# Unread TensorE products at the turn between image groups and round the first state outputs

## The edit

A helper idle_on is new. It multiplies by the averaging matrix into a given bank; nobody reads the result. The call of idle_products ahead of states_out(0) goes from 14 to 21 products, two products go in after each of states_out(0) and states_out(1), and in every round but the last four products go in after the last turn_out and three more after the wait for ScalarE's last copy.

```diff
+                def idle_on(b, n):
+
+                    for _ in range(n):
+                        mm(PS[:, b, 0:HW], avg, piece(xn, 0), start=True, stop=True)
+
...
                 pe.wait_ge(s_dset, 10)
-                idle_products(0, 14)
+                idle_products(0, 21)
                 states_out(0)
+                idle_products(3, 2)
                 states_out(1)
+                idle_products(3, 2)
                 centred(1, h2, 0)
...
                 turn_out(1, 1)
+                if r + 1 < ROUNDS:
+                    pe.wait_ge(s_tg.sem, s_tg.at(r, N))
+                    idle_on(3, 4)
                 pe.wait_ge(s_oe.sem, s_oe.at(r, 4))
+                if r + 1 < ROUNDS:
+                    idle_on(3, 3)
```

## The program it belongs to

```python
h = _L0_tok_ref(x, ...)                      # 2x2 convolution, one attention, output projection
h = h + _L0_attn_ref(_layernorm(h), ...)     # linear recurrence over the tokens with a complex state
h = h + _L0_ffn_ref(_layernorm(h), ...)      # attention with rotary positions, then 8 experts, top 2

# the state layer
B_elems = x.astype(jnp.complex64) @ B_norm.T
_, inner_states = jax.lax.associative_scan(_binop, (L_elems, B_elems), axis=1)
return (inner_states @ C.T).real

# the expert layer
for e in range(NE):
    hh = jax.nn.silu(flat @ w1[e].T) * (flat @ w3[e].T)
    out = out + weights[:, e:e + 1] * (hh @ w2[e].T)
```

## The kernel as it stood

| What | Before |
|---|---|
| median of three executions (lowest to highest) | 941.82 us (938.75 to 944.19) |
| profiled execution, its own time | 943.35 us |
| profiled execution, span | 941.6 us |
| TensorE (PE) busy | 854.6 us, 91% |
| VectorE (DVE) busy | 761.8 us, 81% |
| ScalarE (ACT) busy | 519.6 us, 55% |
| GpSimd (POOL) busy | 225.0 us, 24% |
| mean granted TensorE clock | 0.956 of full |

### Its profile

How to read it: one execution, slowest core, us unless ns; L and a number is a source line. 1 busy time by engine, 2 the same in 40 slices (tenths; PEclk the granted TensorE clock), 3 DMA queues, 4 the chain that set the end, 5 groups by cost and what they waited for, 6 DMA issues and landing times. The chain is left out here.

```text
span 941.6 us, 16121 instructions
## 1 busy us (share of the span) xinstructions
PE 854.6 (91%) x5390; PEld 614.3 (65%) x5390; DVE 761.8 (81%) x1728; ACT 519.6 (55%) x1630; POOL 225.0 (24%) x257
## 2 busy tenths in 40 slices
PE   3988997999998998899989899889998989988998
PEld 2665555877755655688766565568876656566876
DVE  7768876999678886799956988789996789768986
ACT  5734776544481686544447168754445527854444
POOL 8135101222106400122200640012230262002222
PEclk9998999999998999799989899989999989988999
DMA  5000000000100000000010000000000000000000
GB/s 193 2 1 0 1 1 1 1 2 14 39 1 1 0 1 1 0 2 1 14 39 2 1 0 1 1 1 2 9 6 13 2 1 1 1 1 1 1 14 13
DMA packets 11601, 9.09 MB, mean 10 GB/s; under 512 B 9856, under 2 KB 10112, under 8 KB 11520
## 3 DMA queue, kind: packets, MB, share of 16 engines
q1 hardware_dynamic: 11520, 8.08, 3.1%
HBM read 5.72 MB, written 2.36 MB: 9 GB/s over the span
## 5 line engine op out<-in xcount | busy, mean ns | idle before, releaser
L720 ACT ACTIVATE sg<-PS 128x384 f32<-128x384 f32 x264 | 129.3, 491 | 168.1 <-PE PS L1543 164.3
L1114 DVE TENSOR_TENSOR tg<-sg,PS 128x384 f32<-128x384 f32 x264 | 143.3, 548 | 25.2 <-ACT sg L720 21.5
L528 POOL TENSOR_TENSOR km<-tg,km 128x384 f32<-128x384 f32 x88 | 89.1, 1012 | 259.5 <-DVE tg L1114 259.5
L1123 DVE TENSOR_TENSOR km<-tg,km 128x384 f32<-128x384 f32 x176 | 120.5, 685 | 5.9
L1542 PE MATMUL PS<-xs,w1h 128*128 128x384 f32 x264 | 103.8, 393 | 10.2 <-ACT sg L720 10.2
L1557 PE MATMUL PS<-km,w2t 128*64 128x192 f32 x1056 | 105.3, 335 | 2.5 <-DVE km L1123 2.5
L672 ACT ACTIVATE t<-PS,ex 128x128 f32<-128x128 f32 x256 | 90.7, 383 | 20.2 <-DVE ex L994 11.2
L1546 PE MATMUL PS<-xs,w3h 128*128 128x384 f32 x264 | 94.8, 359 | 1.6 <-DVE tg L1114 1.6
L1543 PE MATMUL PS<-xs,w1l 128*128 128x384 f32 x264 | 91.6, 347 | 0.0
L1547 PE MATMUL PS<-xs,w3l 128*128 128x384 f32 x264 | 91.3, 346 | 0.0
L1557 PEld LDWEIGHTS PS<-km,w2t 128*64 128x64 f32 x1056 | 68.0, 136 | 31.5 <-issue 20.5
(11 more groups left out here) (202 smaller groups left out, 1875.5 us busy)
## 6 DMA issues: line engine op xcount, KB each, us to landing
img<-in_x_dram SPq DMA_DIRECT2D x8, 288.0 KB, 3.8
out_dram<-ot SPq DMA_DIRECT2D x16, 144.0 KB, 2.5
km<-in_up_dram SPq DMA_DIRECT2D x2, 704.0 KB, 8.2
wt<-in_small_dram SPq DMA_DIRECT2D x1, 704.0 KB, 6.7
cst<-in_consts_dram SPq DMA_DIRECT2D x1, 544.0 KB, 5.2
w2t<-in_down_dram SPq DMA_DIRECT2D x1, 352.0 KB, 9.3
km<-in_small_dram SPq DMA_DIRECT2D x1, 192.0 KB, 5.3
km<-in_experts_dram SPq DMA_DIRECT2D x1, 64.0 KB, 6.4
```

The costliest lines, as they stand in the source:

```text
L528: nc.gpsimd.tensor_tensor(hh[:, n % HH], tg[:, n % 3], wbs[:, c % 2], ALU.mult).then_inc(s_hp.sem, 1)
L720: A(sg[:, n % 2], PS[:, n % 2, 0:CW], ACT.Silu).then_inc(s_sg.sem, 1)
L1114: V.tensor_tensor(tg[:, n % 3], sg[:, n % 2], PS[:, 2 + n % 2, 0:CW], ALU.mult).then_inc(s_tg.sem, 1)
L1123: V.tensor_tensor(hh[:, n % HH], tg[:, n % 3], wbs[:, c % 2], ALU.mult).then_inc(s_hd.sem, 1)
```

## A guess before measuring

TensorE was taken to be on the path at the turns, VectorE to set the pace in the state stage. 941.8 + 8.5 (turns) - 2.5 (clock) - 1 (state stage) = 946.8 us, with 941.5 to 950 us 8 times in 10.

## Timing with the edit

Change in run time: +0.65%.

The changed kernel takes 948.81 us (median of nine executions, 946.65 to 949.67); the kernel before took 942.87 us beside it (nine executions, 938.75 to 944.19). The ratio is 1.0065 with a 95% interval of 1.0049 to 1.0081: the change makes the kernel slower by 4.6 to 7.6 us. The profiled execution took 947.21 us, its span is 945.4 us against 941.6 us.

What follows compares the result with a forecast made beforehand.

Steps and rivals of the forecast that it cites:

- The turn costs 8.5 us: Turns between rounds: seven unread products take 3.4 us, cover a 0.58 us wait, push 2.8 us; 8.5 us over three.
- Holding the clock at the turn gives back 2 to 3 us: Turns: unread products prevent the clock fall seen at one of three; 3 us back, perhaps 2 in a median execution.
- The state products hold the clock and bring next to nothing: State stage: products fill 3.14 us idle, clock near full; VectorE sets the pace, at most 0.3 us a round, 1 in all.
- The way to the faster side: Turns and later drops: most executions lose clock everywhere, 9 and 6 us come back, 935 us; faster by over 0.5%: 0.12.

## Looking back

### Why the prediction was right, and which of its terms were off

The main cause of the outcome: seven unread products, 3.4 us of work, stand at each of three turns on a path on which only about 0.7 us could be filled. They put 2.66 us into each turn, 8.0 us in all. With the turn products alone the kernel took 948.7 us against 942.73 us before, the whole loss; with the state products alone it took 942.11 us, no difference that can be measured; with the turn products doubled it took 959.22 us. The forecast of 946.8 us against the measured 948.81 us was right in its main step, the price of the turn; behind the small return stood another course of events than the one predicted, and that its size fitted is in part luck.

- **The turn costs 8.5 us.** Predicted as 3.4 us of products less the wait of 0.58 us, three times. Measured 8.0 us. The step held, and the term was 0.5 us too big: the space between the last outputs' turning and the images' turning was 1.00 us from start to start, and the first unread product starts 0.26 us into it, so 0.74 us was free, not the listed 0.58 us.
- **Holding the clock at the turn gives back 2 to 3 us.** The turn did keep the clock, in all nine turns traced with unread products, against four of six without; these are few turns. The amount fits too: 8.0 us added and 6.0 us measured with the turn products alone leave 2.0 us, though the interval of that measurement allows 0.6 to 4.4 us. But the path to it was not the one predicted, which took a fall avoided at the turn as 3 us won and had no term for a fall elsewhere in its place. With turn products the clock fell at the end of the first attention in all nine traced rounds behind a turn, 42.6 to 42.7 us from the turned images to the state stage. Without them the six such rounds took 39.8 us three times, where the clock held, 41.5 us once, where it fell for a shorter time at the same place, and 44.5 and 42.8 us where the turn had lost it. So a kept turn won 1.9 us against the one lost turn and 0.2 us against the other, and lost 2.8 us against a round that had held the clock throughout. A round that had held it throughout paid later: its second attention took 62.4 to 62.7 us, that of every other round, in all five traces, 59.2 to 59.5 us. Between the traces before and after, net of the 2.66 us at the turn, the round whose turn had lost the clock gained 2.3 us and the two that had kept it gained nothing. How the chip places its falls is not shown by these runs. The Trainium skill, "TensorE: Matmul & The Clock Gate", section "What's actually happening", states that the gate follows how busy the engine has recently been, on a rhythm that does not restart with the kernel. The traces agree with it in so far as the projections of the first round, the same instructions at the same 20 us, took 6.83 us in one execution and 5.66 us in the other.
- **The state products hold the clock and bring next to nothing.** The granted clock there rose from 0.58 to 1.00, and the idle 3.14 us are gone. The stretch from first state output to first query product shrank by 0.1 us in the rounds where it took 9.5 and by 0.4 to 0.5 us where it took 9.9, some 1 us over four rounds, the predicted sum, though up to 0.5 us in a round for which 0.3 us had been the bound. The seven more products ahead of it ended 0.1 us late (0.26 us predicted), so 0.7 us is left of it. VectorE sets the pace: busy in all of 4.00 us of the stretch, and TensorE waits 1.18 us for it afterwards. The gain itself is too small to be seen in the times: with these products alone the ratio was 0.9994, interval 0.9967 to 1.0021.
- **The way to the faster side.** It supposed that most executions lose the clock at every turn, and that holding it there would save the later falls as well. The traces without turn products lost two of six turns, and with turn products the fall ahead of the state stage came in every round behind a turn. The later falls were moved, not saved wholesale.

The time came out 2 us above the predicted 946.8 us, and the medians split that as follows, each part smaller than the spread of the executions: the kernel before was 1.1 us slower when measured again (942.87 for 941.82 us), the state products' 1 us did not show in the times (948.81 us with them, 948.7 us without), and the return at the turn was 0.5 us smaller; the turn's own term, 0.5 us too big, made up for the last.

### What to carry to other kernels

Unread products that keep the clock are free only while the engine would have waited. Count the idle time up to the next product that anyone waits for, and fill no more than that: here seven products took 3.4 us where about 0.7 us was free, to guard against a fall of some 3 us that came at two of six turns. Whether the one product that fits would have kept the clock was not run. And before filling a gap for the clock's sake, ask who ends the stretch behind it: in the state stage the granted clock of the first outputs went from 0.58 to 1.00, and VectorE let TensorE win 0.1 to 0.5 us a round.

### What the runs showed of the hardware that was not expected

The mean granted clock and the time went apart: 0.973 at 945.4 us of span with the change, 0.956 at 941.6 us without it. Most of the rise lies where it could win little. From the first unread product of the state stage to the first query product, 19.6 to 20.0 us in each of the four rounds, the clock went from 0.83 to 1.00. The second round, before and after:

```profile
289.12:308.73 19.61, 15.20 (x50) 10.17 (x48) 19.50 (x26) 3.34 (x9) 14.43 (x15) 0.83 0.00 1
```

```profile
292.61:312.24 19.63, 17.98 (x71) 12.73 (x70) 19.59 (x26) 3.52 (x10) 14.44 (x15) 1.00 0.00 0
```

An estimate from these rows: that is some 13 us of missing clock less, of 16 us over the whole span (0.044 of 941.6 us against 0.027 of 945.4 us), and the four stretches together became 0.7 us shorter, since VectorE sets the pace there (19.59 of 19.63 us busy).

A fall avoided at one place came back at another. With turn products the clock fell at the same place of every round behind a turn, and times lay close together (946.41 to 949.96 us in 12 executions). Without them the 23 executions of the kernel before lie in three bunches: four from 938.1 to 938.8 us, twelve from 941.1 to 943.2 us, seven from 946.8 to 947.8 us. The mean granted clock of each execution goes with its bunch: 0.959 in the first, 0.956 to 0.958 in the second, 0.951 in the third. So the slower bunches are executions that spent more of their time at the lower clock; at which places they lost it is not shown, as only one execution of each kernel was traced.
